# A decoder layer on eight cores: attention re-cut to five key blocks a head, four heads a unit in row quarters, with the first gates made on the chip

## The chip, the cores and the metric

One Trainium2 chip, all eight NeuronCores, one launch, no traffic between the cores. Each core takes two of the four 128-row query blocks of one sequence (four sequences, two cores each). The metric is the device time in microseconds of the slowest core. A measurement of this kernel can tell about 2% from no change.

## What is computed

Three residual layers on x (4 x 512 x 128), each on a layer norm of x. Everything is fp32 in the reference.

```
# 1: self-attention, 16 heads of 8 columns, x is the layer norm
R = |i - j|
R_hat = (1 + exp(v)) / (1 + exp(v - w * R))        # one w and v a head
scores = relu(q @ k.T) * R_hat ; scores[j > i] = -inf
x = x + softmax(scores / sqrt(8)) @ val @ Wo + bo
# 2: cross-attention with 77 context rows, one head of 128
# 3: layer norm, attn_w, an expert (128 -> 512 -> 128, gelu) chosen by block, next_w, gelu
```

## The kernel before, in words

A core owns query block A (the earlier one) and B. Core kinds 0 and 1 hold the four blocks in the order (0,1,2,3) or (1,0,3,2); A is slot 0 and B slot 3. A attends to two slots, B to four; where a block may not be seen, a flag of 0 or 1 multiplies its values (L381, L472, L636).

**Queries and keys.** They are projected in fp32, then each is split into three bf16 parts (`split`, L645 to L655, and L370), and a product with a 0/1 matrix `spread` (L828 to L835) puts the six cross terms of a head into 48 rows of `qk_stack`. So a head's scores are one bf16 product over 48 rows (`scores`, L890 to L911). The stack of slots 0 and 1 is built before the loop, that of slots 2 and 3 by "jobs" of six products between steps, with a copy by ScalarE each.

**The gate** R_hat depends on a head and a distance. A strip of 16 heads x 1280 distances is worked out (exponential L447, reciprocal L661, mask L662), written to DRAM (L310) and read back so that each partition gets its own shifted window (`read_gate`, L318): ten reads, 512 bytes a packet, 5.2 MB, on SyncE's queue. The order is A for heads 0 to 3, A for the others, B for heads 0 to 7, B for the others; w1 comes last.

**The loop.** 24 steps: 8 of A (two heads, 2 x 256 scores), 16 of B (one head, 512 scores). A step is: scores on TensorE into one of four banks; for odd steps a relu on ScalarE (L515); on VectorE product with the gate and row maximum in one instruction (L780); the shift by the maximum, on VectorE for even steps (L676), on GpSimd for odd ones (L422); four 128 x 128 turns on TensorE (L920); the exponential on ScalarE (L576, L580); the causal mask on GpSimd as an affine_select on the probabilities of the diagonal block (L406). Four heads make a unit: products with the values in four column quarters (L940), a copy, a turn (L946) and a save. `turn_slot`, `copy_step`, `JOB_SLOT` and `A_AT` set by hand beside which step each thing stands.

**The tail.** Layer 1's end, layers 2 and 3 for A and B, in `STAGES`. A's stages up to `xout_stats` are put at steps 13 to 25; the rest of A stands between B's stages (`A_AFTER`). The products of w2 and next_w (L886) are made at the loop's end (t = 0) and behind B's `attn_out` (t = 1). Products that only keep TensorE working are L802.

Of the kernel before, what the change touches and what calls it, by code (L numbers as in the profile page):

```python
# [13 lines left out]
LN_EPS = 1e-5  # L27

Q_PART = (0, 0, 0, 1, 1, 2)
K_PART = (0, 1, 2, 0, 1, 0)
SLOTS = len(Q_PART)

BLOCKS = ((0, 1, 2, 3), (1, 0, 3, 2))
WINDOWS = (("A", 1), ("A", 0), ("B", 2), ("B", 1), ("B", 0))
NWIN = len(WINDOWS)
# [4 lines left out]

# [6 lines left out]
def decoder_program(nc, rows, proj, strip_in, side_in, row_in, w1_in, w2T_in, out, CL, H):  # L51
    D = P
    QT = len(BLOCKS[0])
    N = QT * P
# [3 lines left out]
    PAIRS = H // 2  # L58
    VW = HD + 1
    HG = 4  # L60
    G = H // HG
# [3 lines left out]
    OWN = (0, 3)  # L65

    A_STEPS, B_STEPS = H // 2, H
    STEPS = A_STEPS + B_STEPS  # L70
    UNITS = 2 * G
    ZS = 6
    SCORE_BANKS = 4
    SCORES_AHEAD = 3
    RECTIFY_AHEAD = 4
    TURN_LAG = 2

    WARM = {"start": 7, "turn": 2}

    def unit_of(s):  # L80
        return s // 2 if s < A_STEPS else G + (s - A_STEPS) // HG

    def heads_of(s):
        if s < A_STEPS:
            u, i = divmod(s, 2)
            return [HG * u + i, HG * u + 2 + i]
        return [s - A_STEPS]

    def last_step(u):
        return 2 * u + 1 if u < G else A_STEPS + HG * (u - G) + HG - 1  # L90

    POOL_STEPS = [s for s in range(STEPS) if s % 2 == 1]
    DVE_STEPS = [s for s in range(STEPS) if s not in POOL_STEPS]


    GATE_WINDOWS = {"A": (0, 1), "B": (2, 3, 4)}
    GATE_HEADS = {"A": (slice(0, HG), slice(HG, H)), "B": (slice(0, H // 2), slice(H // 2, H))}

    with ExitStack() as ctx:
# [3 lines left out]
        def sem(name):  # L105
# [5 lines left out]

        ident = sb("ident", [P, P])
        ones_row = sb("ones_row", [1, P])
        table_probe = sb("table_probe", [1, 1])
        res = sb("res", [P, QT, D])
# [5 lines left out]
        norm_shift = sb("norm_shift", [P, 2])  # L121
        normT = sb("normT", [P, N])
        wproj = sb("wproj", [P, 3 * D])
        residue = sb("residue", [P, 2, 3 * P])
        parts = sb("parts", [P, 2, 3, 3 * P], BF16)
        spread = sb("spread", [P, 2, 3, PAIRS, P], BF16)
        qk_stack = sb("qk_stack", [P, PAIRS, 2, 3 * P], BF16)
        V_ROLES = ("A", "X", "Y", "B", "X_for_A")
        v_all = sb("v_all", [P, len(V_ROLES), H, VW])
        strip_raw = sb("strip_raw", [P, STRIP_COLS + 4])  # L130
        strip_e = sb("strip_e", [P, STRIP_COLS])
        strip_mask = sb("strip_mask", [P, STRIP_COLS])
        strip_vec = sb("strip_vec", [P, 4])
        gate = sb("gate", [P, H, NWIN * P])
        zbuf = sb("zbuf", [P, ZS, 512])
        rowmax = sb("rowmax", [P, ZS, 2])
        probT = sb("probT", [P, 2, HG, QT, P])
        o_sb = sb("o_sb", [P, 2, P])
        ctx_sum = sb("ctx_sum", [P, 2, H, VW])
        ctx_rec = sb("ctx_rec", [P, 2, H])  # L140
# [15 lines left out]
        xkey = sb("xkey", [P, CL])  # L156
        xkey_b = sb("xkey_b", [P, CL])
# [55 lines left out]
        STAGES = ("context", "context_turn", "context_copy", "attn_out", "attn_stats", "attn_rstd", "xnorm",
                  "xnorm_turn", "xnorm_copy", "xscore", "xmax", "xprob", "xprob_turn", "xprob_copy", "xout",
# [5 lines left out]
        dist, flag = strip_raw[:, 0:STRIP_COLS], [strip_raw[:, STRIP_COLS + 2 + k:STRIP_COLS + 3 + k] for k in (0, 1)]  # L220

        block = ctx.enter_context(nc.Block())


        TURN_BANK, QK_BANK, V_BANK = (0, 0), (1, 4), (2, 5)
        OWN_IN_HALF = (0, 1)
        SPARE_BANK = 3


        DUOS = ((0, 1), (2, 3), (4, 5), (6, 7))  # L230
        DVE_PAIR = 1
        DUO_BANKS = ((0, 1), (O_BANK, TAIL_BANK), (O_BANK, TAIL_BANK), (O_BANK, TAIL_BANK))

        JOBS = [("stack", j) for j in range(PAIRS)] + [("side", 0)] + [("weights", t) for t in range(2)]
        JOB_SLOT = (2, 3, 4, 5, 6, 7, 8, 9, 13)
        JOB_BANK = [TAIL_BANK] * (1 + PAIRS) + [2, TAIL_BANK]
# [5 lines left out]
        B_TAIL_BANK = {"context_turn": 2, "attn_out": 1, "xnorm_turn": 2, "xscore": 3, "xprob_turn": 2, "xout": 4,  # L245
                       "fnorm_turn": 2, "xattn": 5, "up": None, "next": 3}
        A_TAIL_BANK = {"xattn": 4, "up": None, "next": 1}
        UP_BANKS = ((0, 5), (TAIL_BANK, O_BANK))
# [6 lines left out]
        WARM_BEFORE = {"xscore": (O_BANK, 2), "xprob_turn": (O_BANK, 1), "xout": (O_BANK, 2), "fnorm_turn": (5, 2),  # L255
                       "xattn": (5, 2), "up": (4, 3)}

        def tail_bank(name, t):
            return bank[:, B_TAIL_BANK[name] if t else A_TAIL_BANK.get(name, TAIL_BANK), :]

        A_AT = {"context": 13, "context_turn": 15, "context_copy": 15, "attn_out": 17, "attn_stats": 17,
                "attn_rstd": 18, "xnorm": 17, "xnorm_turn": 19, "xnorm_copy": 19, "xscore": 21, "xmax": 21,
                "xprob": 21, "xprob_turn": 24, "xprob_copy": 23, "xout": 25, "xout_stats": 24}


        A_AFTER = {"context": ("xout_rstd", "fnorm", "flat"), "context_turn": ("fnorm_turn",),
                   "context_copy": ("fnorm_copy",), "attn_out": ("xattn",), "xnorm": ("xattn_copy",),
                   "xscore": ("up",), "xout": ("next",), "fnorm_copy": ("y",)}  # L270


        def turn_slot(s):
            return s + TURN_LAG - (s >= STEPS - 3)

        def a_tail(s):
            return [name for name in A_AT if A_AT[name] == s]

        def spread_part(copy, which, part):
            of_slot = (Q_PART, K_PART)[which]
            slots = [s for s in range(SLOTS) if of_slot[s] == part]
            even = len({b - a for a, b in zip(slots, slots[1:])}) <= 1
            for run in ([slots] if even else [slots[:-1], slots[-1:]]):
                step = run[1] - run[0] if len(run) > 1 else 1
                dst = spread[:, which, part, :, :].rearrange("p j (i s d) -> p (j i) s d", i=2, d=HD)
                src = ident[:, :].rearrange("p (h o d) -> p h o d", o=1, d=HD).to_broadcast([P, H, len(run), HD])
                last = copy(dst[:, :, run[0]:run[-1] + 1:step, :], src)
            return last  # L290

        def copy_step(u):
            return last_step(u) + 1 + (u == UNITS - 2)

        @block.sync
        def _(sp):
# [24 lines left out]
            for tile in TILES:  # L323
                for part in range(len(GATE_HEADS[tile])):
                    read_gate(tile, part)
# [806 lines left out]
```

## Time and profile before

| | us |
|---|---|
| median of 3 runs | 85.63 (85.31 to 86.34) |
| profiled execution, span of the slowest core | 83.6 |
| spans of the eight cores | 80.0 to 83.6 |
| TensorE busy | 69.3 (83%) |
| VectorE busy | 42.2 (51%) |
| ScalarE busy | 41.6 (50%) |
| GpSimd busy | 28.4 (34%) |

The page gives no total for the profiled execution beyond its span. The median of the runs is 2.0 us above the span; this is taken for what lies around it. The clock lines tell the granted TensorE clock, in tenths of 2.4 GHz in the 40 slices (2.09 us each), and as a share in the windows.

### The profile page before, as it was taken

Reading aid. Unit: us, or ns where it says so; the run is one execution under the profiler, and the core shown is the slowest. Engines: PE = TensorE matmul, PEld = TensorE weight load, DVE = VectorE, ACT = ScalarE, POOL = GpSimd, SP = SyncE. Lnnn points to the kernel's source line nnn. Section 1 sums busy time; section 2 is a strip of 40 time slices with the busy share of each in tenths; the row PEclk is TensorE's granted clock in tenths of the full one; section 3 lists DMA queues with packets and bytes.
Section 4 is the critical chain, followed back from the end, with each engine's and each line's share of the span. In section 5 each row is a group of like instructions: output and inputs, shape, how many; then the busy total and the mean of one; then the engine's idle time right before and its main releaser. Section 6 shows DMA issues by size and latency. Waiting matters only on the chain.

```text
span 83.6 us, 1699 instructions; the slowest of 8 cores (80.0 to 83.6 us)
## 1 busy us (share of the span) xinstructions
PE 69.3 (83%) x600; PEld 51.1 (61%) x600; DVE 42.2 (51%) x154; ACT 41.6 (50%) x102; POOL 28.4 (34%) x62
## 2 busy tenths in 40 slices
PE   2978999764830089999999999999989999999970
PEld 2968888441600065476665666666668759879960
DVE  4368476007200299054717790878872577365200
ACT  0761526666160004497787746686688502471130
POOL 6562603800410041535255442148562242004000
PEclk9999999999555555699999999999999999999997
DMA  0969316678999789989888000000000000000101
GB/s 6 218 166 269 152 20 59 106 96 227 207 235 120 129 160 129 216 198 229 159 210 301 8 0 8 0 0 0 0 0 8 0 0 0 0 8 0 31 0 31
DMA packets 12000, 7.74 MB, mean 93 GB/s; under 512 B 340, under 2 KB 11604, under 8 KB 11992
## 3 DMA queue, kind: packets, MB, share of 16 engines
q1 hardware_dynamic: 11848, 7.55, 43.8%
q10 hardware_dynamic: 144, 0.08, 0.5%
q8 instruction: 5, 0.08, 0.4%
q14 instruction: 3, 0.02, 0.1%
HBM read 7.42 MB, written 0.21 MB: 91 GB/s over the span
## 4 chain that ended last, share of the span: by engine, by line
PE 58%; DMA 27%; DVE 5%; SPq 3%; ACT 2%; issue 2%; DVEq 0%
DMA gate<-strip_scratch 19%; PE bank L920 16%; PE bank L940 8%; PE bank L908 7%; DMA res<-in_rows 6%; PE bank L832 5%; PE bank L802 3%; PE bank L951 3%; PE bank L1012 3%; PE bank L886 2%; DMA strip_scratch<-strip_e 2%; SPq L318 2%; ACT probT L580 1%; DVE strip_e L661 1%; PE bank L946 1%
## 5 line engine op out<-in xcount | busy, mean ns | idle before, releaser
L780 DVE CUSTOM_DVE_ANT_0 zbuf<-bank,gate 128x256 f32<-128x256 f32 (+1 forms) x32 | 16.4, 550 | 19.6 <-DMA gate<-strip_scratch 12.3
L920 PE MATMUL bank<-ident,zbuf 128*128 128x128 f32 x96 | 16.9, 303 | 0.9 <-ACT probT L580 0.5
L908 PE MATMUL bank<-qk_stack 48*128 48x256 bf16 (+1 forms) x32 | 9.3, 345 | 7.7 <-DVE rowmax L780 7.0
L920 PEld LDWEIGHTS bank<-ident,zbuf 128*128 128x128 f32 x96 | 11.0, 150 | 6.2 <-issue 6.2
L422 POOL TENSOR_SCALAR zbuf<-zbuf,rowmax 128x256 f32<-128x256 f32 (+1 forms) x16 | 10.2, 640 | 11.1 <-DVE rowmax L780 11.1
L406 POOL TENSOR_SCALAR_AFFINE_SELECT probT<-probT 128x256 f32<-128x256 f32 x16 | 6.9, 431 | 20.5 <-ACT probT L580 10.8
L832 PE MATMUL bank<-parts,spread 128*128 128x128 bf16 (+1 forms) x96 | 10.9, 263 | 0.6 <-ACT qk_stack L489 0.6
L580 ACT ACTIVATE probT<-bank 128x512 f32<-128x512 f32 x16 | 9.4, 596 | 3.6 <-PE bank L920 3.4
L802 PE MATMUL bank<-ident 128*128 128x128 f32 x46 | 8.8, 339 | 1.6 <-POOL ident L338 1.6
L576 ACT ACTIVATE probT<-bank 128x512 f32<-128x512 f32 x8 | 4.8, 597 | 10.5 <-PE bank L920 10.5
L908 PEld LDWEIGHTS bank<-qk_stack 48*128 48x128 bf16 x32 | 2.3, 94 | 12.4 <-issue 9.5
L832 PEld LDWEIGHTS bank<-parts,spread 128*128 128x128 bf16 x96 | 7.7, 105 | 2.5 <-issue 1.1
L489 ACT CAST qk_stack<-bank 128x384 bf16<-128x384 f32 x15 | 6.9, 480 | 4.5 <-PE bank L832 4.5
L802 PEld LDWEIGHTS bank<-ident 128*128 128x128 f32 x46 | 8.0, 253 | 1.6 <-POOL ident L338 1.6
L940 PE MATMUL bank<-probT,v_all 128*9 128x128 f32 x192 | 7.2, 285 | 0.0
L515 ACT ACTIVATE bank<-bank 128x512 f32<-128x512 f32 x12 | 7.1, 594 | 0.0
L676 DVE TENSOR_SCALAR zbuf<-zbuf,rowmax 128x256 f32<-128x256 f32 (+1 forms) x16 | 7.1, 464 | 0.0
L940 PEld LDWEIGHTS bank<-probT,v_all 128*9 128x9 f32 x192 | 4.5, 92 | 1.6 <-issue 1.0
L393 POOL TENSOR_TENSOR t_rstd<-t_rstd,mhalf 128x1 f32<-128x1 f32 x4 | 2.1, 552 | 5.8 <-DVE t_rstd L687 5.8
L505 ACT COPY w2n<-bank 128x512 f32<-128x512 f32 x2 | 1.2, 586 | 4.0 <-PE bank L886 4.0
L522 ACT COPY o_sb<-bank 128x128 f32<-128x128 f32 x8 | 2.1, 267 | 2.0 <-PE bank L940 1.9
L541 ACT ACTIVATE hid<-bank 128x256 f32<-128x256 f32 x4 | 1.4, 371 | 2.5 <-PE bank L1002 2.4
(142 smaller groups left out, 96.9 us busy)
## 6 DMA issues: line engine op xcount, KB each, us to landing
gate<-strip_scratch SPq DMA_DIRECT2D x6, 512.0 KB, 11.8
gate<-strip_scratch SPq DMA_DIRECT2D x2, 768.0 KB, 13.8
w2T<-in_w2T SPq DMA_DIRECT2D x1, 512.0 KB, 6.4
gate<-strip_scratch SPq DMA_DIRECT2D x2, 256.0 KB, 6.8
w<-in_w SPq DMA_DIRECT2D x1, 512.0 KB, 9.4
side<-in_side SPq DMA_DIRECT2D x1, 384.0 KB, 6.0
res<-in_rows SPq DMA_DIRECT2D x2, 128.0 KB, 3.9
wproj<-in_proj SPq DMA_DIRECT2D x1, 192.0 KB, 4.5
```

Source lines behind the costliest of these rows:

```text
L406: pool.affine_select(out=diag, in_=diag, compare_op=ALU.is_ge, fill=0.0, base=0, pattern=[[0, 2], [1, P]], channel_multiplier=-1).then_inc ...
L422: last = pool.tensor_scalar(zbuf[:, s % ZS, k * w:(k + 1) * w], zbuf[:, s % ZS, k * w:(k + 1) * w], -1.0, rowmax[:, s % ZS, k:k + 1], ALU. ...
L489: return nc.scalar.copy(qk_stack[:, j, f, :], bank[:, b, 0:3 * P])
L515: nc.scalar.activation(bank[:, s % SCORE_BANKS, :], bank[:, s % SCORE_BANKS, :], ACT.Relu).then_inc(rectified, 1)
L580: nc.scalar.activation(probT[:, u % 2, (s - A_STEPS) % HG, :, :].rearrange("p k n -> p (k n)"), bank[:, 4 + s % 2, :], ACT.Exp, scale=sign ...
L676: last = dve.tensor_scalar(z, z, 0.0, rowmax[:, s % ZS, k:k + 1], ALU.max, ALU.subtract)
L780: last = dve.tensor_tensor_reduce(zbuf[:, s % ZS, k * w:(k + 1) * w], bank[:, s % SCORE_BANKS, k * w:(k + 1) * w], gate[:, h, c0:c0 + w][: ...
L802: mm(bank[:, b, 0:P], ident[:, :], ident[:, :], start=True, stop=True)
L832: last = mm(bank[:, b, cols], spread[:, which, part, j, :], parts[:, f, part, cols], start=(part == 0), stop=(part == 2))
L908: last = mm(bank[:, s % SCORE_BANKS, k * w:(k + 1) * w], qk_stack[r, j, t, 0:P], qk_stack[r, j, 0:w // 256, P:3 * P], start=True, stop=True)
L920: last = turn(bank[:, 4 + s % 2, k * P:(k + 1) * P], zbuf[:, s % ZS, k * P:(k + 1) * P], ident[:, :])
L940: last = mm(bank[32 * i:32 * i + VW, O_BANK, 0:P], v_all[:, role, (u % G) * HG + i, :], probT[:, u % 2, i, k, :], start=first, stop=final)
```

## The change

**Slots and key blocks.** The slots are now X, A, Y, B, with X the block before A (kind 1) or before B (kind 0). A head has five key blocks: two (X and A) in an "AX" unit, three (slots 1 to 3) in a "B" unit. The query used with X is A's or B's, chosen by `wq_x`, the query weights times a flag. X's softmax sums are made once with their own maximum and merged later with those of A or B by exp(maximum - common maximum) (`merge_ax`, `merge_b`, `scale_x`, `factors`).

**Scores.** Queries and keys stay fp32; `q_m` is the query times a 0/1 column that keeps one head of each row quarter (with 1/sqrt(8) and the gate's constant in it). A unit is four heads, one in each quarter of 32 rows, scores in banks 0 to 3. The split, `spread`, `qk_stack` and all stack jobs are gone.

**Gates.** ScalarE makes those of the first two AX units with Sigmoid, GpSimd masks them; the strip has 4 windows of 256 instead of 5, and a Sigmoid instead of exponential and reciprocal. The reads are 2 x 256 KB, 2 x 256 KB, 2 x 512 KB, 2 x 512 KB, and w2T moves behind them.

**Mask.** The diagonal block's turn is followed by a bf16 product of an identity with a matrix of 0 and -1e30 that accumulates into the bank. GpSimd's selects on the probabilities are gone, and so are its shifts and ScalarE's relus.

**Order.** Eight units (four AX, four B), one set of score banks. A's tail up to `xattn_copy` stands beside units 5 to 7, some of its copies on ScalarE.

```diff
-Q_PART = (0, 0, 0, 1, 1, 2)
-K_PART = (0, 1, 2, 0, 1, 0)
-BLOCKS = ((0, 1, 2, 3), (1, 0, 3, 2))
-WINDOWS = (("A", 1), ("A", 0), ("B", 2), ("B", 1), ("B", 0))
+SLOTS = ((2, 0, 1, 3), (0, 1, 0, 2))
+SLOT_X, SLOT_A, SLOT_B = 0, 1, 3
+WINDOWS = ((1, 0, 2, 3), (1, 0, 2, 1))
+    ACT_UNITS = 2
...
@@ sync
-            sp.dma_start(w2T[:, :], w2T_in).then_inc(ld_w2, 16)
...
+            read_gate(slice(ACT_UNITS, 3), (0, 1), 0)
+            read_gate(slice(3, G), (0, 1), 1)
+            read_gate(slice(0, 2), (2, 3), 2)
+            read_gate(slice(2, G), (2, 3), 3)
+            sp.dma_start(w2T[:, :], w2T_in).then_inc(ld_w2, 16)
@@ scalar, before the loop
+            nc.scalar.activation(strip_e[:, :], dist, ACT.Sigmoid, bias=neg_v[:, H:H + 1],
+                                 scale=small[:, SM_SW:SM_SW + 1]).then_inc(strip_sigmoid, 1)
+            def make_gate(u, r):
+                g = R * u + r
+                nc.scalar.activation(gate[:, u, r, 0:2 * P], range_ax[:, :], ACT.Sigmoid, bias=neg_v[:, g:g + 1],
+                                     scale=small[:, SM_W + g:SM_W + g + 1]).then_inc(gate_made, 1)
@@ tensor
+            def scores(u):
...
+                if u >= 1:
+                    pe.wait_ge(gated, u)
+                rows_of = [slice(32 * r, 32 * r + 32) for r in range(R)]
+                if is_ax(u):
+                    for k in range(2):
+                        for r in range(R):
+                            last = mm(bank[:, r, k * P:(k + 1) * P], q_m[rows_of[r], i, k * P:(k + 1) * P],
+                                      kT[rows_of[r], k * P:(k + 1) * P], start=True, stop=True)
+                else:
+                    for r in range(R):
+                        last = mm(bank[:, r, 0:3 * P], q_m[rows_of[r], i, 2 * P:3 * P], kT[rows_of[r], P:4 * P],
+                                  start=True, stop=True)
@@ tensor, turn_unit(u, k): four turns of 128 columns, k = 0, 1 (AX) or 0, 1, 2 (B)
+                if n >= 2:
+                    pe.wait_ge(exped, n - 1)
...
+                if diagonal:
+                    last = mm(bank_of_turn(n).rearrange("p (r n) -> p r n", n=P), ident_b[:, :],
+                              causal_b[:, :].rearrange("p (o n) -> p o n", o=1).to_broadcast([P, R, P]),
+                              start=False, stop=True)
@@ vector
+            def gates(u):
...
+                if is_ax(u):
+                    for k in range(2):
+                        for r in range(R):
+                            last = dve.tensor_tensor_reduce(
...
+                else:
+                    for r in range(R):
+                        last = dve.tensor_tensor_reduce(
+                            zbuf[:, u % ZBUFS, r * 3 * P:(r + 1) * 3 * P], bank[:, r, 0:3 * P],
+                            gate[:, i, r, P:4 * P][:, ::-1], 1.0, m_xb[:, r, i:i + 1], ALU.mult, ALU.max,
+                            m_b[:, r, i:i + 1])
+            def shifts(u, r=None):
+                if is_ax(u):
+                    for k in range(2):
...
+                        dve.scalar_tensor_tensor(out=z, in0=z, scalar=0.0, in1=top, op0=ALU.max, op1=ALU.subtract
+                                                 ).then_inc(shifted, 1)
+                else:
...
+                    dve.tensor_scalar(z, z, 0.0, m_b[:, r, u - G:u - G + 1], ALU.max, ALU.subtract
+                                      ).then_inc(shifted, 1)
@@ tensor, the loop
+            for u in range(UNITS):
+                for name in a_tail(u, "start"):
+                    stage(name, 0)
+                if u + 1 < UNITS:
+                    scores(u + 1)
+                if u >= 1:
+                    values(u - 1)
+                for name in a_tail(u, "early"):
+                    stage(name, 0)
+                turn_unit(u, 0)
+                for name in a_tail(u, "mid"):
+                    stage(name, 0)
+                turn_unit(u, 1)
+                for name in a_tail(u, "late"):
+                    stage(name, 0)
+                if not is_ax(u):
+                    turn_unit(u, 2)
+                if u >= 1:
+                    turn_context(u - 1)
+            w2n_products(0)
+            values(UNITS - 1)
+            w2n_products(1)
+            turn_context(UNITS - 1)
```

The places of A's stages are, by unit: 5 early `context`, `context_turn`, `context_copy`; 5 mid `attn_out`; 6 start `attn_stats` to `xscore`; 6 early `xmax`, `xprob`, `xprob_turn`, `xprob_copy`; 6 mid `xout`; 7 start `xout_stats`, `xout_rstd`; 7 early `fnorm`, `flat`, `fnorm_turn`, `fnorm_copy`; 7 mid `xattn`, `xattn_copy`. VectorE does "start", then `gates(u)`, then "early", then `shifts(u)`, then "late". In the tail `up`, `next` and `y` of A stay beside B's stages.

## Rows read from the trace of the kernel before

**Rows 1.** The page: busy time, then granted clock and DMA rate in 40 slices.
```profile
PE 69.3 (83%) x600; PEld 51.1 (61%) x600; DVE 42.2 (51%) x154; ACT 41.6 (50%) x102; POOL 28.4 (34%) x62
...
PEclk9999999999555555699999999999999999999997
...
GB/s 6 218 166 269 152 20 59 106 96 227 207 235 120 129 160 129 216 198 229 159 210 301 8 0 8 0 0 0 0 0 8 0 0 0 0 8 0 31 0 31
```

**Rows 2.** The chain that ended last, its start: start us, us, what.
```profile
7.86 1.16 DVE strip_e L661
...
9.46 1.58 DMA strip_scratch<-strip_e
...
12.58 16.04 DMA gate<-strip_scratch
...
29.07 0.34 DVE zbuf L780
```

**Rows 3.** Timeline, VectorE's L780 at its three stops for a gate.
```profile
19.28 0.42 DVE L780 CUSTOM_DVE_ANT_0 zbuf<-bank,gate 128x256 f32<-128x256 f32 x1 [4.89 <-DMA gate<-strip_scratch]
...
28.64 0.42 DVE L780 CUSTOM_DVE_ANT_0 zbuf<-bank,gate 128x256 f32<-128x256 f32 x1 [7.14 <-DMA gate<-strip_scratch]
...
38.16 0.69 DVE L780 CUSTOM_DVE_ANT_0 zbuf<-bank,gate 128x512 f32<-128x512 f32 x1 [0.31 <-DMA gate<-strip_scratch]
```

**Rows 4.** Windows of the loop: us, busy us of engines, PEclk, DMA share, GB/s.
```profile
28.60:44.00 15.40, 14.43 (x131) 8.98 (x131) 8.86 (x38) 9.03 (x22) 5.95 (x13) 0.80 0.92 183
44.00:61.50 17.50, 17.03 (x169) 10.95 (x168) 12.99 (x42) 12.41 (x33) 8.05 (x14) 1.00 0.10 37
```

**Rows 5.** The same chain inside the loop and the tail, TensorE's pieces.
```profile
36.42 0.49 PE bank L832 x6
...
37.24 0.59 PE bank L920 x4
37.82 0.56 PE bank L940 x16
...
50.27 0.32 PE bank L908
...
51.18 0.99 PE bank L940 x32
...
53.33 0.11 PE bank L946
...
70.69 0.45 PE bank L802 x4
```

**Rows 6.** Timeline ahead of the loop: first statistics and first scores.
```profile
3.96 0.49 DVE L618 BATCH_NORM_STATS2 stats<-res 128x6 f32<-128x128 f32 x2 [1.29 <-DMA res<-in_rows]
...
6.87 0.49 DVE L618 BATCH_NORM_STATS2 stats<-res 128x6 f32<-128x128 f32 x2 [0.31 <-DMA res<-in_rows]
...
14.72 0.40 PE L908 MATMUL bank<-qk_stack 48*128 48x256 bf16 x4
```

**Rows 7.** Groups by line and shape: busy us, mean ns, idle before.
```profile
L780 DVE CUSTOM_DVE_ANT_0 zbuf<-bank,gate 128x512 f32<-128x512 f32 x16 | 10.6, 684 | 4.4 <-ACT bank L515 3.1 <-PE bank L920 1.0 <-DMA gate<-strip_scratch 0.3
...
L780 DVE CUSTOM_DVE_ANT_0 zbuf<-bank,gate 128x256 f32<-128x256 f32 x16 | 5.9, 417 | 15.1 <-DMA gate<-strip_scratch 12.0 <-ACT bank L515 3.1
...
L676 DVE TENSOR_SCALAR zbuf<-zbuf,rowmax 128x512 f32<-128x512 f32 x8 | 4.2, 525 | 0.0
...
L662 DVE SCALAR_TENSOR_TENSOR strip_e<-strip_e,strip_vec,strip_mask 128x160 f32<-128x160 f32 x1 | 0.4, 383 | 0.0
```

**Rows 8.** Timeline of the end: last shift, w2 products, last turns, last result.
```profile
61.96 0.85 POOL L422 TENSOR_SCALAR zbuf<-zbuf,rowmax 128x512 f32<-128x512 f32 x1
...
67.11 0.33 PE L946 MATMUL bank<-ident,o_sb 128*128 128x128 f32 x1
...
69.52 1.06 PE L886 MATMUL bank<-side,w2T 128*128 128x128 f32 x8
...
81.32 0.29 DVE L761 TENSOR_TENSOR y_out<-act_out,res 128x128 f32<-128x128 f32 x1 [3.12 <-ACT act_out L544]
```

More of the change, by code:

```diff
@@ L64, in decoder_program, with is_ax, turns_of, first_turn @@
     TILES = ("A", "B")
-    OWN = (0, 3)
-    A_STEPS, B_STEPS = H // 2, H
-    STEPS = A_STEPS + B_STEPS
+    OWN = (SLOT_A, SLOT_B)
     UNITS = 2 * G
[L72 to L99, printed above, removed]
+    ZBUFS = 3
+    def is_ax(u):
+        return u < G
+    def turns_of(u):
+        return 2 if is_ax(u) else 3
+    def first_turn(u):
+        return 2 * u if is_ax(u) else 2 * G + 3 * (u - G)
+    TURNS = first_turn(UNITS - 1) + 3
+    def shifts_before(u):
+        return 2 * u if is_ax(u) else 2 * G + R * (u - G)
+    ACT_UNITS = 2
+    WARM = {"start": 9, "turn": 2}
     with ExitStack() as ctx:
@@ new lines, in decoder_program, with a_tail @@
+        A_AFTER = {"attn_out": ("up",), "xscore": ("hidden",), "xprob": (), "xout": ("next",),
+                   "fnorm_turn": ("act", "y")}
+        def a_tail(u, place):
+            return [name for name in STAGES if A_AT.get(name) == (u, place)]
+        B_BANK = {"context_turn": 4, "attn_out": 5, "xnorm_turn": 4, "xscore": 7, "xprob_turn": 4, "xout": 6,
+                  "fnorm_turn": 4, "xattn": 7, "next": 4}
+        A_NEXT_BANK = 5
+        UP_BANKS = ((2, 3), (0, 1))
+        W2N_BANK = (0, 1)
@@ L252, in up_half, with tail_out, bank_of_turn @@
             return half, bank[:, UP_BANKS[t][k], half]
[L255 to L295, printed above, removed]
+        WARM_BEFORE = {"xscore": (7, 1), "xprob_turn": (6, 1), "xout": (6, 2), "fnorm_turn": (7, 2),
+                       "xattn": (7, 2), "up": (6, 2)}
+        def tail_out(name, t):
+            if t == 1:
+                return bank[:, B_BANK[name], :]
+            return bank[:, A_NEXT_BANK if name == "next" else TAIL_BANK, :]
+        def bank_of_turn(n):
+            return bank[:, 4 + n % 2, :]
         @block.sync
@@ new lines, in _ @@
+            link(dve.reciprocal(head_c[:, 1:2], head_c[:, 0:1]))
+            dve.tensor_scalar(mask_c[:, :], small[:, SM_MASK:SM_MASK + G], head_c[:, 1:2], SCORE_SCALE,
+                              ALU.mult, ALU.mult).then_inc(mask_ready, 1)
+            dve.wait_ge(strip_sigmoid, 1)
+            dve.tensor_tensor(strip_e[:, :], strip_e[:, :], strip_mask[:, :], ALU.mult).then_inc(strip_ready, 1)
+            dve.wait_ge(ld_proj, 16)
+            for k, f in enumerate((flag_a, flag_b)):
+                last = dve.tensor_scalar(wq_x[:, k, :], wproj[:, 0:D], f, None, ALU.mult)
@@ new lines, in divide @@
+            def divide(t, gs, sums):
+                link(dve.reciprocal(ctx_rec[:, t, :, gs], sums[:, :, :, HD]))
+                n = gs.stop - gs.start
+                for r in range(R) if n > 1 else ():
+                    last = dve.tensor_tensor(
+                        cnorm[:, t, r * 32:r * 32 + n * HD].rearrange("p (g w) -> p g w", w=HD),
+                        sums[:, r, :, 0:HD],
+                        ctx_rec[:, t, r, gs].rearrange("p (g o) -> p g o", o=1).to_broadcast([P, n, HD]), ALU.mult)
+                if n == 1:
+                    last = dve.tensor_tensor(
+                        cnorm[:, t, :].rearrange("p (r g w) -> p r g w", g=G, w=HD)[:, :, gs.start, :],
+                        sums[:, :, 0, 0:HD], ctx_rec[:, t, :, gs].to_broadcast([P, R, HD]), ALU.mult)
+                return last
@@ L823, in project, with project_k, project_values @@
+            def project_k(f):
+                mm(bank[:, K_BANK[f], 0:2 * P], wproj[:, D:2 * D], blocks(2 * f, 2 * f + 2),
+                   start=True, stop=True).then_inc(k_psum, 1)
+            def project_values():
+                for s in range(QT):
+                    last = mm(bank[:, V_BANK, s * P:(s + 1) * P], blocks(s), wproj[:, 2 * D:3 * D],
                               start=True, stop=True)
                 last.then_inc(v_psum, 1)
[L826 to L834 removed]
@@ L931, in values @@
                 if u >= 1:
                     pe.wait_ge(ctx_saved, u)
-                products = ((4, 1), (0, 0)) if u < G else ((0, 0), (1, 1), (2, 2), (3, 3))
-                for role, k in products:
-                    first, final = role == products[0][0], role == products[-1][0]
-                    if final:
-                        pe.wait_ge(masked, 2 * u + 2)
-                    for i in range(HG):
-                        last = mm(bank[32 * i:32 * i + VW, O_BANK, 0:P], v_all[:, role, (u % G) * HG + i, :],
-                                  probT[:, u % 2, i, k, :], start=first, stop=final)
+                i = u % G
@@ new lines, in _ @@
+            project_k(1)
+            scores(0)
+            project_values()
+            side_products()
+            for u in range(UNITS):
+                for name in a_tail(u, "start"):
+                    stage(name, 0)
+                if u + 1 < UNITS:
+                    scores(u + 1)
+                if u >= 1:
+                    values(u - 1)
+                for name in a_tail(u, "early"):
+                    stage(name, 0)
+                turn_unit(u, 0)
+                for name in a_tail(u, "mid"):
+                    stage(name, 0)
+                turn_unit(u, 1)
+                for name in a_tail(u, "late"):
+                    stage(name, 0)
+                if not is_ax(u):
+                    turn_unit(u, 2)
+                if u >= 1:
+                    turn_context(u - 1)
+                for name in a_tail(u, "end"):
+                    stage(name, 0)
```

957 lines of the change are left out of this document (467 added, 490 removed).

## The prediction, made before the change was run

> **What bounds the kernel now.** I read four views in this order. The page first: TensorE is busy for 83% of the span, no other engine for much over half, but the 40 slices show the granted clock at half speed in slices 10 to 15 (21 to 33 us) while the DMA rate stays up [rows 1]. Something starves TensorE there. The chain that ended last says what: after the strip is ready it is one read of the gate, 16.0 us, to 28.6 us [rows 2]. The timeline agrees: VectorE's gate product stops at 19.28 us, works off one unit, stops again until 28.64 us, and the later stop at 38.16 us is only 0.31 us [rows 3]. So up to 28.6 us DMA sets the end, although the first scores were there at 14.72 us [rows 6].
>
> From 28.6 us the chain is all TensorE, and the windows agree: busy 14.4 of 15.4 us and 17.0 of 17.5 us, VectorE 8.9 and 13.0, the clock 0.80 and then 1.00 [rows 4]. A step of A costs TensorE six stack products 0.49, scores 0.32 or more, four turns 0.59, every second step values 0.56 [rows 5]. From 67.4 us (the last turn of the context) a serial tail of small operations runs to 81.6 us, and 2.0 us of output follow [rows 8].
>
> The three stretches are 28.6 us of start, 33.3 us of loop to the last shift (begun at 62.0 us, [rows 8]), 5.5 us to the last context turn (67.4 us), and 16.2 us of tail. Sum 83.6, the span. The median lies 2.0 us above, and I add that at the end.
>
> **The start, to the first gate product of unit 0.** What went away is DMA: unit 0's gate is made on ScalarE, four Sigmoids of 256 columns, while the layer norm is under way, and the mask of it (one GpSimd select) ends before the scores come. So the start is the path to the first scores. Before, it had them at 14.72 + 0.4 us [rows 6]. It is shorter by the split (two VectorE operations of 0.56 and one of 0.36) and by the stack products (6 for two pairs, in one burst of about 1.2 us). The second half of x came at 6.87 us because its DMA was issued fourth [rows 6]; now it is ScalarE's first, I take about 5 us. Step by step, with like operations of the trace: statistics 3.96 and about 5.1 (to 5.9), strip work and `wq_x` to 7.3, both norms to 8.5, first turns and copy to 9.0, keys and second turns to 9.9, copy to 10.4, queries to 11.1, first `q_m` 0.56 to 11.7, scores 0.9 to 12.5. But VectorE copies v_all (512 columns, 0.7) before `gates(0)`, and TensorE makes the values' four products after the scores (0.9). So gates(0) starts at about 12.5 + 0.9 + 0.1 + 0.7 = 14.2 us. The bounds: 12.7 if that copy costs no wait, 16 if the second half of x or ScalarE (which also loads two tables) is as late as before. I take 14.2, the sum.
>
> **The gates that still come by DMA.** Before, the strip was ready at 9.44 and written at 11.04 [rows 2]. The reciprocal of 1.16 us, its additions and the wait on the second statistics are gone: I take ready at 6.7, written at 8.3. From that point 0.5 MB took 8.2 us (11.04 to 19.28) and the next 1.5 MB 9.4 us, 0.16 MB a us [rows 2, 3]. By these the four groups land at 16.5, 19.7, 26.0 and 32.3 us. Their users (units 2, 3, 4 and 6) ask at about 21.0, 24.4, 28.5 and 38.5 us by the sums below. The smallest margin is 2.5 us, at unit 4. At the slowest slices' 59 to 106 GB/s [rows 1] unit 4's gates would come at some 31.5 us: 3 us lost. I take nothing. w2T and w1 are moved behind the reads on SyncE's queue, 1 MB more, landed at about 39; their first users stand after 50 us.
>
> **VectorE in the loop.** L780 at 256 columns follows itself every 0.34 us [rows 2], and the means of the two shapes give 1.04 ns a column [rows 7]. So 128 columns cost 0.21 and 384 cost 0.475 us. AX unit: 8 x 0.21 + 0.15 drain + 2 shifts. The shift is now a scalar_tensor_tensor of 512 columns. The trace has one of 160 columns, 383 ns [rows 7]; with 1.04 ns a column for the other 352 that is 0.75, less some 0.05 of overlap: 0.70 each. Sum 3.25 us. B unit: 4 x 0.475 + 0.15 + 4 shifts of 384 by tensor_scalar, between its shorter form and 525 ns [rows 7], 0.42 each: 3.75 us.
>
> The 512-column tensor_scalar of 525 ns against 684 ns for L780 shows that the AX shift pays for its second tensor [rows 7]. The Trainium skill says why ("VectorE: DVE Perf Modes", the perf-mode tier table): a one-source fp32 operation in SBUF has a doubled mode, one with two tensors has none. Had the AX shift kept it, the eight would cost 0.2 us less each, 1.6 us in all; the trace agrees with the rule and the sum above has it in.
>
> **TensorE in the loop.** AX: scores are 8 products of 128 columns over 32 rows. A full-array fp32 product of 128 columns takes two records of 0.112 us (four records 0.45 us) [rows 5]. The trace has no row quarters; the nearest row is the values in column quarters, 16 records in 0.56, so four at a time [rows 5]. Then AX scores are 0.56 us, B scores (4 products of 384) 8 x 0.336 / 4 = 0.67 us. Without any overlap they would be 1.8 and 2.7 us. I take the quarter rate, as the nearest row. AX then is 0.56 + values 0.56 + 8 turns 1.18 + mask product 0.22 + context turns 0.22 + some 0.6 of gaps where the array's shape changes = 3.4 us; B is 0.67 + 0.74 + 1.76 + 0.22 + 0.11 + 0.6 = 4.1, I take 4.0.
>
> The Trainium skill says of this ("TensorE: Matmul & The Clock Gate", Part 3): four row quarters of 512 columns gave a speed-up of 3.07, not 4. No run here shows it yet. By it B scores would be 0.88 us, 0.2 more a unit, and the total 0.8 us higher.
>
> **How they fit.** There is one set of score banks: scores(u+1) wait for gated(u), and VectorE covers them with its shifts, 1.4 or 1.7 us, against 0.05 + 0.67 + 0.3 of latency. At the quarter rate nothing shows. So an AX unit costs the larger, 3.4 us, a B unit 4.0 us. Four AX 13.6, the merge 0.7, unit 4: 4.0. Units 5 to 7 carry A's tail, in order on VectorE: unit 5 is 2.05 + `context` 1.65 (scale, wait for GpSimd's product, sum, reciprocal, product) + 1.7 = 5.4; unit 6 waits for `attn_out`, which TensorE makes only after the first turns (0.6), then 0.95 + 2.05 + 0.55 + 1.7 = 5.85; unit 7 waits for `xout` 0.5, then 1.1 + 2.05 + 0.6 + 1.7 = 5.95. Loop: 13.6 + 0.7 + 4.0 + 17.2 = 35.5 us, to 49.7. ScalarE has 20 exponentials of 0.6 and the copies, under 25 us: covered. What bounds the loop is thus VectorE and TensorE in turn, where TensorE alone did before. Per us the loop isn't cheaper than before; it starts 14 us earlier and takes A's tail in.
>
> **Behind the last shift.** Turns 1.9 us with latency, then w2 products 0.89 in TensorE's order (they cover the last exponential 0.65), values 0.74, the second w2 products 0.89 (they cover the copy), turn and merge product 0.45: 4.9 us, to 54.6.
>
> **Tail.** From the last turn to the end it was 16.2 us [rows 8]. Its chain is B's, and that stays. Of what stood beside it `up`, `next` and `y` of A remain; the w2 products (1.06) [rows 8] and A's norm and `xattn` go. They were mostly hidden under VectorE's statistics and copies, so I take 0.2 off: 16.0. Bounds 14.5 to 16.5.
>
> **Sum.** 14.2 + 35.5 + 4.9 + 16.0 = 70.6 us of span, and 2.0 around it: 72.6. I say 72.5.
>
> **The rivals.**
> 1. Row quarters run one after another. For it: no row shows them at once, and they write to four banks. Against it: column quarters do overlap [rows 5]. AX scores 1.8 us then overhang the 1.4 us of shifts by 0.75, and TensorE's B unit grows to 6.1. 4 x 0.75 for AX and about 1.2 to 2 a B unit: 6.5 us more, 79 us.
> 2. The coupling is worse than the sums: TensorE in order waits for A's small steps on ScalarE (six or seven round trips at units 5 to 7, 0.3 us each with its semaphores), and the exponential of n-2 gates each turn. One more wait of 0.5 us a unit is 4 us: 76.5 us.
> 3. The gates are late: DMA still ends the wait at unit 4, at the slow slices' rate. 75.5 us.
> 4. Slower than before: TensorE falls to its lower clock and stays there. Its place is the loop with units that wait for each other. For it: at 21 to 33 us the clock was at half, and TensorE had stood still before that; against it: there VectorE waited 7.14 us for a gate, with TensorE behind it [rows 3], here I see no gap over 1.5 us, and in the slices before and after, gaps of that size with them, the clock was full [rows 1]. Price: 3.4 and 4.1 double nearly, + 3.2 an AX and + 3.6 a B unit, 27 us, and the tail's products some 4: up to 103 us. It decides from the point where it costs 13 us, half of the loop.
> 5. The chip doesn't do what the change says, so that early gates gain nothing: unit 2 still waited until 28 us. That would need 20 us for 0.5 MB, against 8.2 [rows 3]: 79 us, small.
>
> **How the numbers follow.** Forecast 0.55, rival 1 0.15, rival 2 0.15, rival 3 0.07, rival 4 0.04, rival 5 0.02, and 0.02 for about no change. Below: start 1.5 less, tail 1.5 less, each alone; both and the B units at 3.75: 69. Above: rival 1 at 79. The range of 69 to 79 reaches over rivals 1 to 3 and leaves out what of rival 1 lies above 79, rival 4, and luck on both unknowns at once. My forecast's own range is 70 to 75. Faster by over 2% 0.94, within 2% 0.02, slower 0.04.
>
> **What would show it.** First gate product at 14.2 (12.7 to 16) and no DMA wait over 0.5 us after it; AX units 3.4 us apart, unit 4 4.0, units 5 to 7 about 5.7; four row quarters of a score in 0.67 us on TensorE's row; 4.9 us from last shift to last context turn, 16.0 from there to the end; the clock near full from the first unit on. The forecast is wrong if the scores take over 1.5 us a unit, if a gate stops VectorE, or if the last context turn comes after 58 us.

## The result, and the profile after

The changed kernel takes 89.40 us (median of 6 runs, 88.70 to 92.89), the one before 86.15 us (6 runs). The ratio is 1.044 (95% interval 1.035 to 1.053): slower, where 72.5 us was forecast. The profiled execution took 91.27 us, its slowest core 89.5 us; it is one of the two slowest of the six, and the ratio is formed from the other four.

The page first (busy times, granted clock, DMA rate in 40 slices of 2.24 us):

```profile
PE 65.6 (73%) x538; PEld 49.9 (56%) x538; DVE 44.8 (50%) x198; ACT 32.4 (36%) x80; POOL 13.1 (15%) x32
...
PEclk9999999655899995555559999999859999855699
...
GB/s 0 277 140 116 10 43 45 263 129 57 48 47 81 90 216 104 67 90 49 203 293 57 4 0 7 0 0 4 0 0 7 0 0 0 0 0 29 0 0 29
```

ScalarE and GpSimd lost 9 and 15 us of work against [rows 1], and TensorE 4. But the DMA rate is lower than before in most slices from the fifth on, and the clock is at half in four places (slices 8 to 10, 16 to 21, 30, and 36 to 38, late in the tail) where it was in one. 2 MB fewer are moved, and they take as long. The chain that ended last says where (start us, us, what):

```profile
6.18 0.20 DVE strip_e L573
...
6.40 2.32 DMA strip_scratch<-strip_e
...
15.27 23.10 DMA gate<-strip_scratch
...
40.89 1.66 PE bank L892 x8
...
54.66 0.89 PE bank L892 x8
...
78.81 2.00 PE bank L1022 x8
```

The strip is ready at 6.4 us, 3 us earlier than in [rows 2]. Then one read of the gate, of 512 KB, issued at 15.27, ends at 38.4: 23.1 us, where the one of 768 KB in [rows 2] took 16.0. VectorE's timeline shows what waited (two lines of core 2, then one each of cores 1 and 4):

```profile
13.74 0.28 DVE L613 CUSTOM_DVE_ANT_0 zbuf<-bank,gate 128x128 f32<-128x128 f32 x1
...
38.60 0.62 DVE L623 CUSTOM_DVE_ANT_0 zbuf<-bank,gate,m_xb 128x384 f32<-128x384 f32 x1 [10.28 <-DMA gate<-strip_scratch]
...
29.92 0.62 DVE L623 CUSTOM_DVE_ANT_0 zbuf<-bank,gate,m_xb 128x384 f32<-128x384 f32 x1 [1.29 <-DMA gate<-strip_scratch]
...
40.12 0.62 DVE L623 CUSTOM_DVE_ANT_0 zbuf<-bank,gate,m_xb 128x384 f32<-128x384 f32 x1 [9.60 <-DMA gate<-strip_scratch]
```

The first gate product of unit 0 stands at 13.74 us; in [rows 3] the first one stood at 19.28 and the steady run began at 28.64. So the start was won. Units 0 to 3 never stop for a gate. Unit 4 does, at 28.3 us, for 10.3 us on core 2, 8.1 to 9.6 us on cores 0, 4, 6 and 7, 1.3 and 1.7 us on cores 1 and 5, and not at all on core 3. (On core 0 the row names L915, a product of unit 3 for which unit 4 does not wait; its scores were ready at 28.1 us, so there too it was the gate.) The groups by shape show that the operations themselves cost what was worked out (busy us, mean ns):

```profile
L613 DVE CUSTOM_DVE_ANT_0 zbuf<-bank,gate 128x128 f32<-128x128 f32 x32 | 7.1, 284 | 1.1 <-PE bank L887 1.1
...
L636 DVE SCALAR_TENSOR_TENSOR zbuf<-zbuf,m_ax 128x512 f32<-128x512 f32 x8 | 5.7, 756 | 0.1
...
L641 DVE TENSOR_SCALAR zbuf<-zbuf,m_b 128x384 f32<-128x384 f32 x16 | 5.6, 413 | 0.0
```

So the first suspicion is DMA from the strip. One thing about the strip changed that the prediction never weighed: it has four windows instead of five, so a head's row in DRAM is 1024 floats long, and rows begin 4096 bytes apart instead of 5120.

### The profile page after: what moved, and what is told of

It is laid out like the page before. It is cut to its first block, busy times and chain, and to the rows that moved or that the text cites. A ratio compares the mean times of both kernels' runs of the same rounds, so it can differ in the third digit from the quotient of the medians.

```text
span 89.5 us, 1514 instructions; the slowest of 8 cores (80.5 to 89.5 us)
## 1 busy us (share of the span) xinstructions
PE 65.6 (73%) x538; PEld 49.9 (56%) x538; DVE 44.8 (50%) x198; ACT 32.4 (36%) x80; POOL 13.1 (15%) x32
## 4 chain that ended last, share of the span: by engine, by line
PE 38%; DMA 32%; DVE 12%; SPq 7%; ACT 3%; issue 2%; POOL 1%; ACTq 0%; DVEq 0%
DMA gate<-strip_scratch 26%; PE bank L911 9%; SPq L272 7%; DVE zbuf L623 5%; DMA small<-in_small 4%; PE bank L1022 3%; PE bank L816 3%; PE bank L892 3%; PE bank L961 3%; PE bank L867 3%; DMA strip_scratch<-strip_e 3%; PE bank L938 2%; PE bank L915 1%; PE bank L1012 1%; ACT probT L438 1%
## 5 line engine op out<-in xcount | busy, mean ns | idle before, releaser
L623 DVE CUSTOM_DVE_ANT_0 zbuf<-bank,gate,m_xb 128x384 f32<-128x384 f32 x16 | 8.9, 614 | 10.8 <-DMA gate<-strip_scratch 10.3
L892 PE MATMUL bank<-kT,q_m 32*128 32x384 f32 x32 | 4.4, 629 | 11.5 <-DVE m_b L623 11.5
L892 PEld LDWEIGHTS bank<-kT,q_m 32*128 32x128 f32 x32 | 1.5, 214 | 12.3 <-DVE m_b L623 11.7
L613 DVE CUSTOM_DVE_ANT_0 zbuf<-bank,gate 128x128 f32<-128x128 f32 x32 | 7.1, 284 | 1.1 <-PE bank L887 1.1
L636 DVE SCALAR_TENSOR_TENSOR zbuf<-zbuf,m_ax 128x512 f32<-128x512 f32 x8 | 5.7, 756 | 0.1
L641 DVE TENSOR_SCALAR zbuf<-zbuf,m_b 128x384 f32<-128x384 f32 x16 | 5.6, 413 | 0.0
L887 PE MATMUL bank<-kT,q_m 32*128 32x128 f32 x64 | 3.4, 334 | 1.2 <-POOL q_m L335 0.6
L399 ACT ACTIVATE gate<-range_ax,neg_v,small 128x256 f32<-128x256 f32 x8 | 4.2, 590 | 0.0
L887 PEld LDWEIGHTS bank<-kT,q_m 32*128 32x128 f32 x64 | 2.6, 218 | 2.5 <-issue 1.8
L938 PE MATMUL bank<-probT,v_all 128*9 128x128 f32 x96 | 3.4, 273 | 0.8 <-ACT ctx_b L455 0.8
L915 PE MATMUL bank<-causal_b,ident_b 128*128 128x512 bf16 x8 | 3.8, 475 | 0.0
L361 POOL TENSOR_TENSOR t_rstd<-t_rstd,mhalf 128x1 f32<-128x1 f32 x2 | 1.1, 552 | 16.6 <-DVE t_rstd L693 16.6
## 6 DMA issues: line engine op xcount, KB each, us to landing
w2T<-in_w2T SPq DMA_DIRECT2D x1, 512.0 KB, 13.6
w<-in_w SPq DMA_DIRECT2D x1, 512.0 KB, 10.3
```

The costliest lines, as they stand in the source:

```text
L613: last = dve.tensor_tensor_reduce(zbuf[:, u % ZBUFS, z:z + P], bank[:, r, k * P:(k + 1) * P], gate[:, u, r, ABOVE[k]][:, ::-1], 1.0, 0.0, ...
L623: last = dve.tensor_tensor_reduce(zbuf[:, u % ZBUFS, r * 3 * P:(r + 1) * 3 * P], bank[:, r, 0:3 * P], gate[:, i, r, P:4 * P][:, ::-1], 1.0 ...
L636: dve.scalar_tensor_tensor(out=z, in0=z, scalar=0.0, in1=top, op0=ALU.max, op1=ALU.subtract).then_inc(shifted, 1)
L641: dve.tensor_scalar(z, z, 0.0, m_b[:, r, u - G:u - G + 1], ALU.max, ALU.subtract).then_inc(shifted, 1)
L887: last = mm(bank[:, r, k * P:(k + 1) * P], q_m[rows_of[r], i, k * P:(k + 1) * P], kT[rows_of[r], k * P:(k + 1) * P], start=True, stop=True)
L892: last = mm(bank[:, r, 0:3 * P], q_m[rows_of[r], i, 2 * P:3 * P], kT[rows_of[r], P:4 * P], start=True, stop=True)
```

## The experiments

**Theory S:** rows of the strip a power of two apart collide when they are read. **Rival C:** the smaller strip or the shape of its reads (4 and 8 heads instead of 4, 12 and 8) is slow by itself. Behind either: does DMA account for the whole miss?

### Row distance 5120 bytes again (a_row1280)

```
+        ROW = 1280
+        strip_dram = nc.dram_tensor("strip_scratch", [H, ROW], F32, kind="Internal").ap()
...
+            sp.dma_start(bass.AP(tensor=strip_dram.tensor, offset=0,
+                                 ap=[[ROW, H], [STRIP_COLS, CHUNKS], [1, STRIP_COLS]]), strip_e[:, :]
...
+                                 bass.AP(tensor=strip_dram.tensor, offset=units.start * R * ROW + w * WIN,
+                                         ap=[[1, P], [ROW, (units.stop - units.start) * R], [1, P]])
```

> The changed kernel with the strip's rows in DRAM 1280 floats (5120 bytes) apart, as they were before, instead of 1024 floats (4096 bytes); nothing else differs. Theory S (rows a power of two apart collide in DRAM when eight cores read them): the gate of unit 4 lands near 26 to 28 us on every core, no stop over 2 us, and the time falls by 8 to 11 us, to 78 to 81 us. Rival C (the small strip, or the shape of the reads with 4 and 8 heads, is slow whatever the distance): unit 4 still waits until 36 to 40 us on the slow cores, time 88 to 90 us.

80.11 us (4 runs), ratio to the kernel before 0.941 (0.924 to 0.958). By bytes, instructions and order this is the changed kernel; only the distance of the rows in DRAM differs. The page's DMA line (slices of 1.95 us), its timeline and its windows (us, busy us of the engines, clock, DMA share, GB/s; core 0), and last the window of the kernel before that holds the like part of its tail:

```profile
GB/s 3 248 153 175 34 5 116 143 93 188 286 195 204 204 195 421 120 0 0 0 4 0 8 0 0 4 0 0 0 8 0 0 0 0 0 0 34 0 0 34
```
```profile
29.31 0.62 DVE L624 CUSTOM_DVE_ANT_0 zbuf<-bank,gate,m_xb 128x384 f32<-128x384 f32 x1
...
67.28 0.35 DVE L768 TENSOR_SCALAR fnorm<-res,t_mv,t_rstd 128x128 f32<-128x128 f32 x1 [0.60 <-POOL t_rstd L368]
...
67.44 2.08 PE L1023 MATMUL bank<-w2n,hid 128*128 128x128 f32 x8
...
70.16 0.42 PE L999 MATMUL bank<-ident,fnorm 128*128 128x128 f32 x1
```
```profile
40.70:52.00 11.30, 7.34 (x84) 4.37 (x82) 9.45 (x36) 4.63 (x15) 1.62 (x3) 1.00 0.01 2
52.00:58.20 6.20, 6.20 (x55) 5.60 (x56) 1.35 (x8) 3.11 (x8) 0.00 (x0) 0.72 0.01 3
58.20:65.40 7.20, 5.69 (x36) 4.30 (x34) 2.84 (x12) 2.51 (x5) 0.55 (x1) 1.00 0.00 0
65.40:72.80 7.40, 7.40 (x32) 6.84 (x32) 2.67 (x10) 1.09 (x5) 1.06 (x2) 0.54 0.03 9
```
```profile
71.00:83.60 12.60, 9.89 (x72) 8.65 (x70) 3.86 (x16) 3.99 (x11) 1.06 (x2) 0.96 0.04 12
```

In slices 10 to 14 the rate is 188 to 286 GB/s where the changed kernel's is 47 to 90, the reads are over by 33 us, and unit 4 starts between 27.4 and 30.4 us on the eight cores with no wait for a gate. It is the row distance, and Rival C is out. That only a power of two is bad, as theory S has it, the next runs test. The window from 65.4 us is another loss, taken up below.

### Row distances 4160, 4608 and 6144 bytes (a_row1040, a_row1152, a_row1536)

The edit is that of a_row1280 with `ROW = 1040`, `1152` or `1536`.

> The changed kernel with rows 1040 floats (4160 bytes) apart: hardly more memory, but no power of two. Theory S: as with 1280, 78 to 81 us; if only partly, the distance of a few 64-byte lines is too small to spread the rows, and it lies between. Rival C: 88 to 90 us.

> The changed kernel with rows 1152 floats (4608 bytes) apart. Theory S1: 512 bytes past 4096 is far enough, 79 to 81 us. Rival S3 (1280 is a lucky distance and the effect wears off slowly from 4096 on): between 82 and 90 us.

> The changed kernel with rows 1536 floats (6144 bytes) apart. Theory S1 (only a distance at or close to a power of two, as 4096, 4160 and 8192 bytes, collides): 79 to 81 us, as with 1280. Rival S2 (any distance that is a multiple of 2048 bytes collides to a degree): the gate of unit 4 comes at 30 us or later on some cores, 82 to 90 us.

1040: 93.83 us (5 runs, 93.64 to 95.21), slower still than with 4096 bytes; cores 1, 2, 4 and 7 waited 10.9 to 13.4 us for gates. I had expected 78 to 81 us, or a value between, so in its first form, that a power of two is what hurts, theory S is wrong. 1152: 80.26 us, 0.933 (0.924 to 0.942), as fast as 1280 and as S1 had it, with waits of 0.8 us at most. 1536: 82.93 us, 0.964 (0.953 to 0.975), above the 79 to 81 of S1; no core waited for a gate, so S2 isn't what made it 2 us slower. So 64 bytes past 4096 don't help, 512 bytes do. Which bits of an address the memory uses to spread accesses, no run here shows.

The trace of 1536 tells where most of its 2 us went in the profiled execution. Its slowest core is 5, with 81.2 us, the next one has 79.7. TensorE's timeline on that core, and on core 0 of the changed kernel:

```profile
31.34 0.62 PE L934 MATMUL bank<-probT,v_all 128*9 128x128 f32 x8 [2.10 <-issue]
```
```profile
34.85 0.62 PE L933 MATMUL bank<-probT,v_all 128*9 128x128 f32 x8 [6.40 <-issue]
```

Between two value products of unit 2 TensorE stood for 2.10 us and waited for nothing that the profile shows, and VectorE then waited 2.29 us for the scores of unit 5. Stops at this place are 6.40, 6.26 and 3.12 us long on cores 0, 4 and 6 of the changed kernel, where the longer wait for unit 4's gate hides them, 1.2 to 6.6 us on six cores with 4160 bytes, 2.02 and 1.20 us on two cores with 4608, and none is over 1 us with 5120. The long ones come with the slow reads; what TensorE lacked there is not shown.

### The same on the kernel before (b_row2048)

```
+        ROW = 2048
...
-            sp.dma_start(strip_dram.rearrange("h (c n) -> (h c) n", n=STRIP_COLS), strip_e[:, :]
+            sp.dma_start(bass.AP(tensor=strip_dram.tensor, offset=0,
+                                 ap=[[ROW, H], [STRIP_COLS, CHUNKS], [1, STRIP_COLS]]), strip_e[:, :]
```

> The kernel before with rows 2048 floats (8192 bytes) apart instead of 1280. Theory S: its reads slow down as those of the changed kernel did, by some 10 us at the first large read (28.6 becomes 36 to 40 us), time 93 to 98 us. Rival C: no difference, 86 us.

157.15 us (4 runs, 148.42 to 160.93), from 86.0. Its timeline and the DMA line of its page:

```profile
30.59 0.42 DVE L781 CUSTOM_DVE_ANT_0 zbuf<-bank,gate 128x256 f32<-128x256 f32 x1 [16.81 <-DMA gate<-strip_scratch]
...
72.51 0.42 DVE L781 CUSTOM_DVE_ANT_0 zbuf<-bank,gate 128x256 f32<-128x256 f32 x1 [39.70 <-DMA gate<-strip_scratch]
```
```profile
GB/s 102 260 77 16 18 24 64 72 41 27 50 23 61 52 65 35 31 60 58 62 36 82 46 75 55 45 90 37 37 89 33 87 7 0 4 0 0 4 17 17
```

The same bytes in the same reads, and the second stop of [rows 3] moved from 28.64 to 72.51 us. I had expected 10 us and got 71: the sign was right and the size far too small. The effect needs nothing else of the change.

### No late gate at unit 4 (a_oneB)

```
-            read_gate(slice(0, 2), (2, 3), 2)
-            read_gate(slice(2, G), (2, 3), 3)
+            read_gate(slice(0, 1), (2, 3), 2)
...
-                            gate[:, i, r, P:4 * P][:, ::-1], 1.0, m_xb[:, r, i:i + 1], ALU.mult, ALU.max,
+                            gate[:, 0, r, P:4 * P][:, ::-1], 1.0, m_xb[:, r, i:i + 1], ALU.mult, ALU.max,
```

> The changed kernel reads the B windows of the first unit's four heads only and uses them in all four B units (so B's attention is computed with the wrong gates); 1.5 MB of gate reads are left out of 3. It shows the loop with no DMA wait at unit 4. If DMA alone took the forecast's gain: unit 4 starts within 0.5 us of unit 3's last shift, at about 28.5 us, and the time is 75 to 79 us, near the forecast. If loop and tail are slower by themselves (clock, in-order waits): 80 us or more, with the stop gone.

80.77 us, 0.940 (0.925 to 0.955): as a_row1280, though half of the gate bytes are gone and the row distance is still 4096. Two ways to take the late gates away end at the same time, so these cost about 9 us, and what is left above the forecast, some 8 us, is not late gates. (On core 6 unit 3 still waited 2.3 us for its gate; unit 4 began between 28.0 and 30.5 us on the eight cores.) It lies just inside what I had given to "slower by themselves".

### The tail's clock (a_warm)

In a_row1280 `fnorm` of B ends at 67.63 us and its turn (L999) starts at 70.16. TensorE's queue stood between them: A's `next` products took 2.08 us for eight records (1.16 at full clock), with four keep-warm records behind them (1.06 instead of 0.61). The clock in that window is 0.54; in the tail of the kernel before it was 0.96 from 71.0 us to the end. Ahead of it TensorE was busy 5.69 of 7.20 us.

```
-        WARM_BEFORE = {"xscore": (7, 1), "xprob_turn": (6, 1), "xout": (6, 2), "fnorm_turn": (7, 2),
+        WARM_BEFORE = {"xscore": (7, 2), "xprob_turn": (6, 5), "xout": (6, 2), "fnorm_turn": (7, 2),
```

> The kernel of a_row1280 with more products that only keep TensorE working in B's tail: before xscore 2 instead of 1, before xprob_turn 5 instead of 1. With row distance 1280 the tail took 19.8 us on the slowest core, 3.6 more than before the change, and the granted clock was 0.54 over 7.4 us of it. Theory K (the lower clock is what the tail lost, and it fell because TensorE had more idle time ahead of it): clock 0.9 or more there, tail 16.5 to 17.5 us, time 77 to 78.5 us. Rival O (A's up and next products, in order between B's steps, are what B waits for, whatever the clock): tail still 19 us or more, time 80 us or a little over for the added products.

77.53 us, 0.900 (0.889 to 0.912). The page's clock line, then its windows and the chain (core 6):

```profile
PEclk9999659998555899999999999998579999999999
```
```profile
52.00:59.20 7.20, 6.98 (x61) 6.17 (x61) 2.48 (x12) 3.31 (x10) 0.00 (x0) 0.76 0.01 2
59.20:66.00 6.80, 6.35 (x44) 5.12 (x42) 2.83 (x12) 2.32 (x5) 0.55 (x1) 1.00 0.00 0
66.00:70.00 4.00, 4.00 (x30) 3.63 (x30) 2.27 (x9) 1.24 (x5) 1.06 (x2) 1.00 0.00 0
```
```profile
63.79 1.16 PE bank L817 x10
...
67.53 1.09 PE bank L1023 x8
...
69.07 0.11 PE bank L999
```

Five more products, placed where TensorE waited anyway, keep the clock at 1.00. A's `next` takes 1.09 us in the chain instead of 2.01, and from the last context turn's end (59.2) to the end it is 16.6 us instead of 19.6 (the 19.8 of the expectation is counted from about the turn's start). Theory K holds, Rival O doesn't.

The cores of a_row1280 among themselves say the same. On core 4 the clock stayed at 1.00 without the products, and its tail is 16.6 us; on the seven others it fell. With the products it stayed up on all eight, and from the last context turn to the end of `y_out` each took 14.6 us, as core 4 did (the seven others 16.2 to 17.9). So the clock is the loss; what decides on a core whether it falls is not shown. Core 4, then core 0:

```profile
59.30:75.90 16.60, 12.36 (x81) 10.12 (x80) 5.75 (x23) 4.54 (x12) 1.61 (x3) 1.00 0.03 8
```
```profile
58.50:78.10 19.60, 15.45 (x82) 13.07 (x81) 5.80 (x23) 4.55 (x12) 1.61 (x3) 0.83 0.02 7
```

The stretch ahead, from the last shift to the last context turn, has 0.76 in a_warm too. There also two cores with the same 59 products tell the price: core 1 of the changed kernel, with the clock at 1.00, and core 0 of a_row1280:

```profile
56.40:61.30 4.90, 4.90 (x59) 4.40 (x58) 1.41 (x8) 3.06 (x9) 0.00 (x0) 1.00 0.01 3
```
```profile
51.90:58.50 6.60, 6.60 (x59) 5.92 (x58) 1.45 (x9) 3.19 (x9) 0.00 (x0) 0.74 0.01 2
```

4.9 us against 6.6: the clock costs 1.7 us here.

### What the chip-made gates are worth (a_dmagates)

The base is a_row1280.

```
-    ACT_UNITS = 2
+    ACT_UNITS = 0
...
-            read_gate(slice(ACT_UNITS, 3), (0, 1), 0)
-            read_gate(slice(3, G), (0, 1), 1)
-            read_gate(slice(0, 2), (2, 3), 2)
-            read_gate(slice(2, G), (2, 3), 3)
+            for k in range(G):
+                read_gate(slice(k, k + 1), (0, 1), k)
+            read_gate(slice(0, 2), (2, 3), 4)
+            read_gate(slice(2, G), (2, 3), 5)
...
-            mask_gate(0)
-            mask_gate(1)
```

> The kernel of a_row1280 with no gates made on the chip: all four AX units' gates are read from the strip (4 MB instead of 3), unit by unit. It tells what chip-made gates are worth. If my sums of the start hold: the first unit's gate (0.5 MB) lands about 15 to 16.5 us instead of a start at 14 to 16, the next ones every 3 us, the B gates at 32 us instead of 26, so unit 4 waits some 3 us and the time is 82 to 84 us. Rival: the reads keep up by themselves and ScalarE's eight Sigmoids were on the path of the start, so 79 to 81 us, no worse than with them.

83.53 us, 0.974 (0.960 to 0.987), 3.4 us above a_row1280. The first product comes at 13.6 to 17.9 us instead of 13.8 to 15.9, and seven of the cores wait 0.8 to 4.2 us in all for gates, most of it ahead of the first product and not at unit 4 (0.9 us at most, where I had expected 3). The chip-made gates help, as forecast, but by some 3 us. The rest of the earlier start is there without them; how much of it the smaller strip, the shorter path to it and the reads unit by unit give each is not shown.

Two variants weren't tried: a_warm with more keep-warm products in units 6 and 7, and the 4096-byte distance with a_warm's products. So no run shows what would keep the clock up behind the last shift.

## Why the prediction was wrong

**The step that failed** is "The gates that still come by DMA". It took 0.16 MB a us over from [rows 2, 3] for another layout of the strip. The gates for unit 4 came at 38.4 us on core 2, not at 26.0: 2 MB in the 29.7 us from the first read's issue at 8.7, some 0.07 MB a us, and the margin of 2.5 us became a wait of 10.3. Rival 3 had the right place and the right mechanism (DMA ends the wait at unit 4) at 3 us and a chance of 0.07; its "slowest slices" of [rows 1] were taken for the worst that could be. Nothing in the trace of before spoke of the row distance; the diff did, in `NWIN`, and it was read only for the number of bytes.

The wait had a second price: TensorE stood still for over 10 us, the clock was at half when it went on, and the scores of unit 5 took 1.66 us where those of unit 7 took 0.89.

Core 2 after the change, and core 0 of a_row1280, against the steps of the sum (us; the last context turn ends a stretch):

| stretch | forecast | after | a_row1280 |
|---|---|---|---|
| start of unit 0 | 14.2 | 13.7 | 15.9 |
| start of unit 4 | 28.5 | 38.6 | 29.3 |
| unit 4 to the last shift's end | 21.2 | 24.9 | 22.6 |
| last shift to last context turn | 4.9 | 6.6 | 6.6 |
| from there to the end | 16.0 | 19.4 | 19.6 |
| span | 70.6 | 89.5 | 78.1 |

The last column is the forecast's own case, with the DMA step as I had assumed it, and it still is 7.5 us over: its 80.1 us too lie outside the range of 69 to 79. Some 4.7 us of that are the clock, in the last two stretches. So a second step failed beside the first, "Tail", which put the going of the products at a gain of 0.2 us. Step by step:

- **Start:** right in its bounds. First products between 13.7 and 16.0 us over the cores.
- **AX units:** the four and the merge took 13.4 us in a_row1280, 14.3 by my terms. That unit 4 then stood at 29.3, near the 28.5, is luck: a start 1.7 us late and a stretch 0.9 us short.
- **VectorE's operations:** right. 0.21 us between 128-column products; the AX shift 756 ns (0.75 forecast), the B shift 413 ns (0.42); the 384-column product 614 ns, 0.54 apart (0.475, so 0.25 us a unit short).
- **Row quarters:** they do run four at a time. Eight records of 384 columns took 0.89 us in the chain; 0.67 was forecast, 2.7 without overlap. Rival 1 is out. The Trainium skill's figure for it ("TensorE: Matmul & The Clock Gate", Part 3, a speed-up of 3.07 for four row quarters) gave 0.88 us; the trace agrees. VectorE's shifts cover most of it: in a_row1280 unit 4 took 3.6 us.
- **Units 4 to 7:** 1.4 us short in all. In a_row1280 unit 4 took 3.6 us, not 4.0; but from unit 5's first product to unit 6's it was 7.9 us (6.95 by my terms) and from there to unit 7's 7.1 (5.9); unit 7 then took 4.1 (4.35). The clock was 1.00 in all of it. In the chain these stretches go from TensorE to ScalarE, GpSimd and VectorE and back by A's small steps, as rival 2 had it, at a third of its price; no run tested it by itself.
- **Last shift to last context turn:** 1.7 us short, and all of it is the clock, 0.74 there: at 1.00 it took 4.9 us. That this is the forecast to the tenth is in part luck: A's `fnorm` turns and its `xattn` (L1006) also stood there and were not in the sum.
- **Tail:** 3.6 us short in a_row1280, and 3.0 of them were the clock, as a_warm shows. I worked out which instructions leave the tail and took their going as a small gain. They may be what had kept TensorE's clock up: in [rows 8] w2 products of 1.06 us ran in it, and A's norm products stood there too. No run put them back; a_warm shows that other products in the gaps do it.
- **Rival 4** (slower by the clock for the whole loop) didn't come about. In a_row1280 the loss by the clock is real, but it lies behind the loop, 4.7 us; in the changed kernel the clock was at half in two stretches of the loop as well.
- **Chances:** 0.04 for slower was far too little. A transfer whose rate came from one layout was carried into another with a 2.5 us margin, in a place where each us late costs one.

With the row distance put right the change gains, 0.941 of before, and 0.900 with five keep-warm products; forecast was 72.5 of 85.6 us, 0.85.

## What to carry to other kernels

When a change alters the shape of a DRAM tensor that many partitions read by rows, look at the distance of the rows in bytes before taking over any DMA rate; if it has come to or near a power of two, try another. Here 64 bytes of padding were not enough and 512 were. A DMA that just makes it in the sum deserves a price for a rate two or three times lower, above all where all eight cores read alike. And where work is taken out of a serial tail, check what TensorE does in the gaps: products that looked like a load may have been what kept the clock.

## What the runs showed that I had not expected

- The same reads of 5.2 MB: 86.0 us with rows 5120 bytes apart, 157.2 us with 8192. Of 3.1 MB: 80.1 us at 5120, 80.3 at 4608, 82.9 at 6144, 93.8 at 4160, 89.4 at 4096.
- The slowness is uneven over the cores: in the changed kernel unit 4 started at 27.5 us on core 3 and at 40.1 on core 4. Whether the cores hinder each other or each itself was not tried.
- Two cores of one memory domain share some 716 GB/s (the Trainium skill, "HBM Reference", Specifications). The gate reads ran at 43 to 90 GB/s a core in the slow slices on core 2, so the limit here was not that one.
